# Rank rows of gate and up for four batches in one masked product, and attention steps written out

**Profile.** The page is one execution under the profiler, slowest core; times in us unless marked ns, Lnnn a source line. Parts: engine busy times, 40 slices in busy tenths (PEclk is TensorE's granted clock), DMA queues, the critical chain, the costliest instruction groups (busy, mean ns, idle before and its releaser), DMA issues. The chain is left out here.

```text
span 1416.3 us, 31654 instructions
## 1 busy us (share of the span) xinstructions
PE 1380.5 (97%) x7384; PEld 1159.6 (82%) x7384; DVE 975.2 (69%) x2066; ACT 858.6 (61%) x2193; POOL 623.5 (44%) x786
## 2 busy tenths in 40 slices
PE   6999999998999999999999999999999999999997
PEld 5788889976888888878888788788887888888885
DVE  5944455676777667787777687777766877776774
ACT  3232243456766667776666677766666766666663
POOL 3100000024555556655555565555555655555552
PEclk9999999999999999999999999999999999999999
DMA  6632224443122124232111233222213232222210
GB/s 184 205 132 78 78 94 141 164 148 105 53 54 57 54 54 144 82 91 54 53 54 54 82 113 91 78 56 55 54 54 111 86 114 61 64 53 56 54 53 15
DMA packets 128321, 119.62 MB, mean 84 GB/s; under 512 B 86921, under 2 KB 108554, under 8 KB 125242
## 3 DMA queue, kind: packets, MB, share of 16 engines
q1 hardware_dynamic: 119058, 80.24, 19.7%
q0 software_dynamic: 7984, 33.73, 7.4%
q10 hardware_dynamic: 1152, 4.19, 0.7%
HBM read 109.70 MB, written 12.71 MB: 86 GB/s over the span
## 5 line engine op out<-in xcount | busy, mean ns | idle before, releaser
L1360 ACT CAST pt_h<-ps 128x512 fp32r<-128x512 f32 x320 | 184.4, 587 | 227.4 <-PE ps L1007 222.8
L629 POOL TENSOR_SCALAR prob<-prob,rden 128x640 f32<-128x640 f32 x256 | 212.1, 834 | 242.5 <-DVE rden L1846 242.4
L1852 DVE TENSOR_TENSOR pt_l<-ps,pt_h 128x512 fp32r<-128x512 f32 x320 | 217.2, 687 | 135.2 <-ACT pt_h L1360 133.0
L1841 DVE CUSTOM_DVE_ANT_0 ps<-ps,mask,rs_q 128x640 f32<-128x640 f32 x256 | 226.6, 885 | 22.6 <-PE ps L991 20.0
L1354 ACT ACTIVATE prob<-ps,negmax 128x640 f32<-128x640 f32 x256 | 205.5, 804 | 60.2 <-DVE negmax L1841 58.2
L1007 PE MATMUL ps<-ident,prob 128*128 128x128 f32 x1280 | 182.9, 273 | 0.0
L1007 PEld LDWEIGHTS ps<-ident,prob 128*128 128x128 f32 x1280 | 154.6, 141 | 25.5 <-POOL prob L629 0.6
L732 PE MATMUL ps<-w_h,x_hl 128*128 128x512 f32 x384 | 159.1, 414 | 3.3 <-DVE acc L1864 1.8
L734 PE MATMUL ps<-w_h,x_hl 128*128 128x512 f32 x384 | 150.9, 393 | 0.0
L733 PE MATMUL ps<-w_l,x_hl 128*128 128x512 f32 x384 | 150.2, 391 | 0.0
L623 POOL TENSOR_TENSOR part_s<-q_raw,turn 128x512 f32<-128x512 f32 x62 | 80.2, 1294 | 109.3 <-ACT q_raw L1329 109.3
(11 more groups left out here) (261 smaller groups left out, 3321.7 us busy)
## 6 DMA issues: line engine op xcount, KB each, us to landing
kc<-in_k_cache SPq DMA_DIRECT2D x512, 32.0 KB, 1.7
vc<-in_v_cache SPq DMA_DIRECT2D x512, 32.0 KB, 1.7
x_hl<-x_scratch POOLq DMA_DIRECT2D x30, 512.0 KB, 3.9
w_raw<-in_w SPq DMA_DIRECT2D x8, 1024.0 KB, 5.0
turn<-turn_scratch SPq DMA_DIRECT2D x31, 256.0 KB, 2.7
w_raw<-in_wq POOLq DMA_DIRECT2D x6, 1024.0 KB, 5.6
w_raw<-in_wo POOLq DMA_DIRECT2D x6, 1024.0 KB, 5.9
w_gu<-in_w_gu SPq DMA_DIRECT2D x11, 512.0 KB, 3.8
```

The lines of the kernel that those rows point to most:

```text
L629: pool.tensor_scalar(prob[s][:, h], prob[s][:, h], rden[:, s, h:h + 1], 1.0, ALU.mult, ALU.mult).then_inc(prob_ready, 1)
L1360: act_e.copy(pt_h[(s + t) % 2][:], ps[:, PT[t % 2]]).then_inc(pt_high, 1)
L1841: dve.tensor_tensor_reduce(x, x, mask[par][:], rs_q[:, s, h:h + 1], 3.4e38, ALU.add, ALU.min, negmax[:, s, h:h + 1]).then_inc(masked, 1)
L1852: dve.tensor_tensor(pt_l[x][:], ps[:, PT[t % 2]], pt_h[x][:].bitcast(F32), ALU.subtract).then_inc(pt_low, 1)
```

**Timings so far.**

| what | value |
| --- | --- |
| time, median of 3 runs (lowest to highest) | 1414.1 us (1414.02 to 1415.69) |
| the profiled execution's own time | 1417.97 us |
| span of the profile | 1416.3 us |
| busy: PE, PEld, DVE, ACT, POOL | 97%, 82%, 69%, 61%, 44% |
| PE busy from 0 to 35 us | 23.03 of 35.00 us |
| PE busy from 35 to 66 us | 30.22 of 31.00 us |
| PE busy from 66 to 180, from 180 to 290 us | 114.00 of 114.00, 110.00 of 110.00 us |
| PE busy from 343 to 410.6 us (the first two steps) | 67.39 of 67.60 us |
| PE busy from 290 to 343 us (granted clock 0.94) | 44.51 of 53.00 us |
| PE's first product | 9.45 us |
| instruction queues q8 and q14 | 51 and 76 packets, 0.84 and 0.62 MB |

**Computes.**

```python
def L1(x, ...):                        # gated MLP with one adapter (rank 16) per batch
    def lora_add(base, inp, A, B):
        Ab, Bb = A[0][lora_indices], B[0][lora_indices]
        t = jnp.einsum('bri,bni->bnr', Ab, inp)
        return base + jnp.einsum('bor,bnr->bno', Bb, t) * 0.5
    gate = lora_add(jnp.einsum('bnh,fh->bnf', x, W_gate), x, A_gate, B_gate)
    up = lora_add(jnp.einsum('bnh,fh->bnf', x, W_up), x, A_up, B_up)
    act = jax.nn.silu(gate) * up
    return lora_add(jnp.einsum('bnf,hf->bnh', act, W_down), act, A_down, B_down)

x = x + L0(x, ...)   # x W^T, 8 experts of rank 16, the two best by gated logits
x = x + L1(x, ...)   # above; F = 1376, D = 512
x = x + L2(x, ...)   # one 512 x 512 matrix per batch, picked by index
x = x + L3(x, ...)   # attention: 32 query heads, 8 key heads of 128, 512 paged keys + 128 new, RMS norm, rope
# x: (8, 128, 512) float32
```

**Change tried.**

- The rank rows of gate and up for four batches are now one product: the columns are gate or up, batch and rank (128 in all), in three split products for each of four pieces, 512 tokens wide. VectorE keeps the rows of the token's own batch (`own_four`), ScalarE and VectorE split them into high and low, and products with selecting matrices (`sel_h`, `sel_l`) copy them to the three stacked places that the gate/up rank products read.
- The first half's rank rows stand after the seventh base product of the first layer, the second half's between the first gate/up products. The transposes of h stand after four base products instead of three, and the tables for rope are made partly by GpSimd.
- The down adapter's rank rows are laid out three times in the same way, so that one product for each batch takes the place of three.
- The steps of the attention and their loads are written out; the loops over them and the semaphore increments of `settle` are gone. The loops of the gate/up tiles stay on TensorE, ScalarE and VectorE.
- Loads are in another order: the first layer's small matrices come first, the adapters' rows after the first layer's weights.

```diff
-    a_pair = {n: y.take(n, [P, KD, PAIRS, COPIES, 2 * R]) for n in ("a_gate", "a_up")}
+    ar_h, ar_l = (y.take(f"ar_{n}", [P, 2, KD, 2, 4, R], F32R) for n in "hl")
+    sel_h, sel_l = (Region(r_arena + at_s * KB // 4, 2 * KB).take(f"sel_{n}", [P, 4, COPIES, 2 * R], F32R) for n, at_s in (("h", 121), ("l", 127)))
...
-            step(0, 0, 0, 0)
-            step(1, 1, 1, 0)
-            with eng.Fori(1, NB // 2 - 1) as c:
-                step(2 * c, 0, None, 0)
-                step(2 * c + 1, 1, None, 0)
-            with eng.Fori(1, BLOCKS) as k:
-                for phase in range(-2, 2):
-                    step(NB * k + phase, phase % 2, phase, k)
-                with eng.Fori(1, NB // 2 - 1) as c:
-                    step(NB * k + 2 * c, 0, None, k)
-                    step(NB * k + 2 * c + 1, 1, None, k)
-            step(STEPS - 2, 0, None, BLOCKS)
-            step(STEPS - 1, 1, None, BLOCKS)
+            for n in range(STEPS):
+                near = n % NB if n % NB < 2 else n % NB - NB
+                blk = (n + 2) // NB
+                if near >= -2 and blk < BLOCKS:
+                    step(n, n % 2, near, blk)
+                else:
+                    step(n, n % 2, None, blk)
...
+            sp.dma_start(aw[:], a["aw"]).then_inc(aw_loaded, 16)
             sp.dma_start(ids[:], a["ids"]).then_inc(rows_loaded, 16)
-            sp.dma_start(aw[:], a["aw"]).then_inc(aw_loaded, 16)
             for q in range(PAIRS):
                 sp.dma_start(xa[:, q], a["x"][q]).then_inc(x_loaded[q], 16)
             sp.dma_start(w0[:], a["w0"]).then_inc(w0_loaded, 16)
             sp.wait_ge(rows_loaded, 16)
             rows = [sp.value_load(ids[0:1, b:b + 1], min_val=0, max_val=15) for b in range(NB)]
+            sp.wait_ge(w0_loaded, 16)
             for b in range(NB):
-
-                row = rows[b]
-                for name, dst in (*a_raw.items(), ("a_down", a_down)):
-                    sp.dma_start(dst[:, b], a[name][ds(row, 1)].rearrange("o p k r -> (o p) k r")).then_inc(lora_loaded, 16)
-                sp.dma_start(b_down[b * R:(b + 1) * R, :], a["b_down"][ds(row, 1)].rearrange("o r f -> (o r) f")
-                             ).then_inc(lora_loaded, 16)
+                for name, dst in a_raw.items():
+                    sp.dma_start(dst[:, b], a[name][ds(rows[b], 1)].rearrange("o p k r -> (o p) k r")).then_inc(lora_loaded, 16)
...
-            with sp.Fori(1, STEPS // 2) as c:
-                load_step(2 * c, 0)
-                load_step(2 * c + 1, 1)
+            for m in range(2, STEPS):
+                load_step(m, m % 2)
...
-            pool.memset(td_pad[:], 0.0).then_inc(td_zero, 1)
-            pool.wait_ge(lora_loaded, 16 * 4 * NB)
-
-            for name, dst in a_pair.items():
-                for c in range(COPIES):
-                    for half in range(2):
-                        pool.tensor_scalar(dst[:, :, :, c, half * R:(half + 1) * R],
-                                           a_raw[name][:].rearrange("p (q o) k r -> p o k q r", o=2)[:, half],
-                                           1.0, 1.0, ALU.mult, ALU.mult).then_inc(rows_laid, 1)
+            columns = ident[:].rearrange("p (q n) -> p q n", n=2 * R)
+            pool.tensor_scalar(sel_h[:, :, 0], columns, 1.0, 1.0, ALU.mult, ALU.mult).then_inc(rows_laid, 1)
+            pool.tensor_scalar(sel_h[:, :, 2], columns, 1.0, 1.0, ALU.mult, ALU.mult).then_inc(rows_laid, 1)
+            pool.tensor_scalar(sel_l[:, :, 1], columns, 1.0, 1.0, ALU.mult, ALU.mult).then_inc(rows_laid, 1)
+            pool.tensor_scalar(sel_h[:, :, 1], columns, 0.0, 0.0, ALU.mult, ALU.mult).then_inc(rows_laid, 1)
+            pool.tensor_scalar(sel_l[:, :, 0], columns, 0.0, 0.0, ALU.mult, ALU.mult).then_inc(rows_laid, 1)
+            pool.tensor_scalar(sel_l[:, :, 2], columns, 0.0, 0.0, ALU.mult, ALU.mult).then_inc(rows_laid, 1)
+            pool.wait_ge(x_loaded[1], 16)
+            for dst, name in ((len_i, "lens"), (lang_i, "lang")):
+                pool.dma_start(dst[:], a[name].partition_broadcast(P)).then_inc(ids_loaded, 16)
+            pool.dma_start(inv_f[:], a["inv_f"].partition_broadcast(P)).then_inc(ids_loaded, 16)
+            pool.dma_start(norm_w[:, 0, :], a["q_norm"].partition_broadcast(P)).then_inc(ids_loaded, 16)
+            pool.dma_start(norm_w[:, 1, :], a["k_norm"].partition_broadcast(P)).then_inc(ids_loaded, 16)
+            pool.wait_ge(lora_loaded, 16 * 2 * NB)
+
+            for hf in range(2):
+                for g, raw in enumerate(a_raw.values()):
+                    rows = raw[:, 4 * hf:4 * hf + 4].rearrange("p b k r -> p k b r")
+                    pool.tensor_scalar(ar_h[:, hf, :, g], rows, 1.0, 1.0, ALU.mult, ALU.mult).then_inc(pool_step, 1)
+                    pool.wait_ge(pool_step, 2 + 2 * hf + g + 1)
+                    pool.tensor_tensor(ar_l[:, hf, :, g], rows, ar_h[:, hf, :, g].bitcast(F32), ALU.subtract).then_inc(rows_laid, 1)
+            pool.wait_ge(sin_ready, 2)
+            ct, st = tables[2:4]
+            lo, hi = (norm_w[:, 1, n * 64:(n + 1) * 64].unsqueeze(1).to_broadcast([P, NB, 64]) for n in range(2))
+            pool.tensor_tensor(ct[:, :, 0:64], trig[:, 1], lo, ALU.mult)
+            pool.tensor_tensor(ct[:, :, 64:128], trig[:, 1], hi, ALU.mult)
+            pool.tensor_tensor(st[:, :, 0:64], trig[:, 0], lo, ALU.mult)
+            pool.tensor_tensor(st[:, :, 64:128], trig[:, 0], hi, ALU.mult).then_inc(pool_step, 1)
+            pool.wait_ge(pool_step, 7)
+            pool.tensor_scalar(st[:, :, 64:128], st[:, :, 64:128], -1.0, 1.0, ALU.mult, ALU.mult).then_inc(tables_ready, 1)
...
+            pool.wait_ge(lora_loaded, 16 * (3 * NB + 1))
+            high, low = slice(0, 2 * 2 * R), slice(2 * 2 * R, STACK)
+            pool.tensor_scalar(bd[high], bd_raw[high], 1.0, 1.0, ALU.mult, ALU.mult).then_inc(down_laid, 1)
+            for n in range(2):
+                pairs = slice(2 * n, 2 * n + 2)
+                pool.tensor_scalar(bd_round[low], bd_raw[low, pairs], 1.0, 1.0, ALU.mult, ALU.mult).then_inc(pool_step, 1)
+                pool.wait_ge(pool_step, 8 + n)
+                pool.tensor_tensor(bd[low, pairs], bd_raw[low, pairs], bd_round[low].bitcast(F32), ALU.subtract).then_inc(down_laid, 1)
+                pool.wait_ge(down_laid, 2 + n)
+            pool.wait_ge(up_done, 2 * FT)
+            pool.memset(td_pad[:], 0.0).then_inc(down_laid, 1)
...
-            for n in range(3):
+            for n in range(4):
                 base(n)
             pe.wait_ge(consts_ready, 1)
             turn_h(0)
             turn_h(1)
-            base(3)
+            base(4)
             pe.wait_ge(w0_low, KD + 1)
-            for n in range(4):
+            for n in range(5):
                 low_rank(n)
-            for n in range(4, 2 * KD):
+            RANK_BANK, COPY_BANK = (3, 5), (7, 4)
+
+            def rank_rows(hf):
+                pe.wait_ge(rows_laid, 6 + 2 * hf + 2)
+                to = ps[:, RANK_BANK[hf]]
+                rh, rl = (x[:, hf].rearrange("p k g b r -> p k (g b r)") for x in (ar_h, ar_l))
+                pe.wait_ge(x1_high, hf + 1)
+                for k in range(KD):
+                    pe.matmul(to, rh[:, k], x1_h[:, hf, k], start=k == 0, stop=False)
+                    pe.matmul(to, rl[:, k], x1_h[:, hf, k], start=False, stop=False)
+                pe.wait_ge(x1_low, hf + 1)
+                for k in range(KD):
+                    mm = pe.matmul(to, rh[:, k], x1_l[:, hf, k], start=False, stop=k == KD - 1)
+                mm.then_inc(t_full, 1)
+
+            def copy_rows(hf):
+                pe.wait_ge(t_low, hf + 1)
+                for g in range(2):
+                    wait(pe, t_ready, 2 * hf + g - 1)
+                    for q in range(2):
+                        to, cols = ps[0:STACK, COPY_BANK[g], pair_cols(q)], slice(2 * q, 2 * q + 2)
+                        for n, (sel, t) in enumerate(((sel_h, t_h), (sel_l, t_l))):
+                            mm = pe.matmul(to, sel[:, 2 * g + q].rearrange("p c n -> p (c n)"), t[:, cols].rearrange("p b t -> p (b t)"),
+                                           start=n == 0, stop=n == 1)
+                    mm.then_inc(t_copied, 1)
+
+            for n in range(5, 2 * KD):
                 base(n)
+                if n == 6:
+                    rank_rows(0)
                 low_rank(n)
-
-
-            pe.wait_ge(x1_ready, 2 * KD)
-            for n, (name, bank) in enumerate((("a_gate", 4), ("a_up", 6))):
-                pe.wait_ge(rows_laid, 2 * COPIES * (n + 1))
-                for q in range(PAIRS):
-                    for k in range(KD):
-                        mm = pe.matmul(ps[0:STACK, bank + q // 2, pair_cols(q % 2)],
-                                       a_pair[name][:, k, q].rearrange("p c r -> p (c r)"), xb[:, q // 2, k, pair_cols(q % 2)],
-                                       start=k == 0, stop=k == KD - 1)
-                    if q % 2 == 1:
```

(214 more changed lines are left out.)

41 lines of the change are left out of this document (10 added, 31 removed).

**Outcome.** Change in run time: -0.84%.

The changed kernel took 1402.6 us (median of 4, 1402.34 to 1403.22) against 1414.32 us (median of 4) of the kernel before: ratio 0.9916, 95% interval 0.9902 to 0.9930, 11.7 us less. The profiled execution of the kernel before had taken 1417.97 us, 3.7 us over its median, so the two traces differ by more than the medians: their spans by 15.7 us.

| place | before, us | after, us | difference |
| --- | --- | --- | --- |
| TensorE's first product | 9.45 | 6.37 | -3.1 |
| first transpose of x1, behind the first gate/up tile | 77.91 | 70.85 | -7.1 |
| first down product | 200.9 | 193.8 | -7.1 |
| first low part of an attention output | 343.0 | 334.7 | -8.3 |
| last low part of an attention output | 1407.8 | 1393.7 | -14.1 |

The account below looks back on a forecast made before the run. TensorE was taken to bound the kernel where the change acts. Rank rows -7.7, third layer -3.7 and attention -2 sum to -13.4 us, so about 1401 us, range 1393 to 1409.

Parts of the forecast that it names:

- 7.7 us for the rank rows: Gate and up rank rows stage: -6.6 - 1.8 - 0.8 + 1.5 = -7.7 us net.
- 3.7 for the down adapter: Third layer: two of three 512-column products go for each of eight batches, 16 x 0.232 = 3.7 us off a busy TensorE.
- 2 for the written-out attention: Attention steps written out: short waits at the changes of weights go, 2 us.
- the second half's chain: Rank rows through VectorE, with two transfers by ScalarE: the second half arrives 1 to 2 us late, priced at +1.5 us.
- the forecast's terms would have given 9.2: Rank rows stage, gains without the late chain: 6.6 us of TensorE work, 1.8 and 0.8 us of waits.
- 6.6 were expected: TensorE work on the rank rows: 14.1 us of old products replaced by 7.5 us, so 6.6 us go.
- 2.6 were: TensorE's waits: 1.8 us before the transposes of h and 0.8 us before the rank products go.
- the 7.5 us that were forecast: New rank-row products on TensorE: 24 x 0.232 + 16 x 0.12 = 7.5 us.
- The wait for the gates: Transposes of h waited 1.83 us for VectorE; a fourth base product before them was to cover that.
- a rival of 20 us for fetching written-out code: Attention: fetching twenty written-out step bodies stalls TensorE 1 us each, 1423 us in all; given little (slower overall 0.06).

Follow-up runs that it names:

- two kernels edited only behind the first 78 us: Changed kernel with the down adapter's product issued three times, 1404.43 us; changed kernel with only the attention's inner loops put back, 1404.38 us.

**Why the prediction was right, and which of its terms were not.**

**The main cause.** Of the 11.7 us, 5.3 come from writing out the attention's outer loop: with nothing else changed the kernel before took 1409.2 us against 1414.5. The rest, 6.6 us, arose mostly in the first 78 us. The first transpose of x1, which stands behind the first layer and the first gate/up tile, moved from 77.9 us (77.4 in a second trace of the old code) to 70.9 us, and stood at 71.6 to 73.2 us in three more traces of the new code. Two parts make this up. The order of the first loads is worth 0.8 to 2.6 us: with it put back the kernel took 1405.2 us, against 1402.6 for the changed kernel and 1404.4 for two kernels edited only behind the first 78 us. The remade rank rows are worth 2.8 to 4.0 us between the first product and that transpose (68.46 us before, 64.48 to 65.64 in the four traces). A last 0.8 us come from the down adapter. How the 6.6 us divide was read from traces; the rank rows have no run of their own.

**The total was right, in part by luck.** The forecast was 1401 us, from 7.7 us for the rank rows, 3.7 for the down adapter and 2 for the written-out attention. Measured were 2.8 to 4.0, 0.8, and 5.3; and 0.8 to 2.6 for the loads, which it did not price. Two terms too big, one too small and one left out cancelled.

**The rank rows: the chain through VectorE was under-sized.** The forecast let the second half's chain (low part, mask, high copy, low part, copies) arrive 1 to 2 us late. TensorE waited 3.07 us for it and then ran some 3 us at a low clock; in the changed kernel's trace eight copying products there took 0.21 us each instead of 0.12. The cause is four rope-table products that stood in VectorE's order ahead of the masking, two of them stretched from 0.69 to 1.77 us while GpSimd made tables of its own. With them moved behind, the wait was gone, the clock stayed at 1.00, and the stage took 60.7 us, 7.8 less than before. Without a late chain the forecast's terms would have given 9.2: TensorE's busy time between the two marks fell by 5.1 us (65.16 to 60.06) where 6.6 were expected, and its idle time by 2.7 (3.30 to 0.60) where 2.6 were. The 40 new products themselves took about the 7.5 us that were forecast (0.23 and 0.12 us each); where the other 1.5 us went was not followed. The wait for the gates, which the forecast took to be covered by a fourth base product, kept 1.15 us in the changed kernel's trace and nothing to 0.85 us in others with that code; why it varies is open.

**The down adapter: busy was not bound.** The forecast took 3.7 us off because TensorE showed no idle time. But the way round from one adapter product to the next, some 9.4 us of VectorE (residual, low parts, weights, low part of x2) and then the adapter's products, takes 12.55 us, and TensorE's other work happened to just fill it. With one product for three the period stayed at 12.58 us and a gap opened ahead of the adapter's products; with the product issued three times it stayed at 12.57 and the gap closed. The first and the last period of the stage are worth 0.8 us together (88.6 to 87.8 us over the eight batches, and 88.6 with the product issued three times). A shorter chain on VectorE, which should set the saving free, was not tried.

**The written-out attention: the loss was at the loop's restart.** The forecast saw TensorE busy throughout inside the loops, gave 2 us for short waits at changes of weights, and held against it a rival of 20 us for fetching written-out code. The stretch that it read lay ahead of the first restart of the outer loop. The plain steps are 33.6 us in a loop or written out, and with only the inner loops put back the attention was as fast (1058.8 us from the first to the last output against 1059.0). What costs is the jump back to the head of the outer loop's body, eight steps of code: GpSimd stood for 3.48 us behind it and the step took 35.82 us for 33.64. The work inside that body is not the cause, for with all loops put back its first pass, before any jump back, took no longer than written out (68.49 against 68.44 us for two steps). Put back into the changed kernel, the loops cost 10.2 us: there TensorE itself stood for 2.58 us between two products without a wait between them, ran at 0.62 of its clock after it, and nine instruction packets were on the queues in 18 us. The rival has it the wrong way round: the code that ran straight on showed no such stall. The Trainium skill, Runtime: NRT & Kernel Launch, section Instruction fetch mechanics, says that prefetch is sequential and that a taken branch to a target outside the present window has to fetch it before execution goes on. The traces agree as far as they go: a stall of 2.58 us behind the long jump, none at the jump over two steps. That fetching is what TensorE and GpSimd stood for is inferred; the traces show only that they waited for nothing else on record.

**What stays open.** Why the same loops cost 5.3 us in the kernel before and 10.2 in the changed one is not settled. Part of the difference is scatter: against the two kernels of 1404.4 us it is 8.4 and not 10.2, and the attention's stretch in the traces differs by 7.2 us in the kernel before and by 7.8 in the changed one. Another part is TensorE's own stall, 2.3 and 2.6 us at the two restarts in the second and about 0.6 us in the first; which place in the code decides that was not tried.

**What to carry to other kernels.**

Before pricing work taken off an engine that shows no idle time, follow the other engines' chain round one period of the stage: if it closes in the same time, the saving becomes a wait. Judge loops by the steps just behind the jump back of the longest body and not by the mean step: bodies of two steps cost nothing visible here, a body of eight steps cost 2 to 5 us on the step behind each return. Before calling a difference of 2 us the worth of an edit, look whether kernels that leave that place alone differ as much. When an engine's work is moved, see what else stands ahead of the new chain in its order.

**What the runs showed of the hardware that was not expected.**

- Behind a restart of the eight-step loop body engines stood still where the profile shows nothing that they waited for: TensorE for 2.31 and 2.58 us between two products without a wait between them, GpSimd for 3.31 us at the second of these restarts, and for 3.48 and 3.53 us in the kernel before.
- VectorE's products of two SBUF tables took 1.77 us instead of 0.69 while GpSimd multiplied tables. One of GpSimd's took 3.35 us instead of 1.31, beside VectorE's low part of x1 (two SBUF inputs as well) both with and without the tables there. The Trainium skill, SBUF — State Buffer, section Who interferes with whom, states that a VectorE instruction with two SBUF inputs contends with a GpSimd instruction that reads SBUF; the trace agrees.
- TensorE's granted clock fell from its upper level of 2.4 GHz to the lower of 1.2 behind waits of 2.58 us (0.62 in the next window of 4 us), 3.07 us (0.53 in a window of 2 us) and 3.48 us (0.50 from 326 to 330 us in the kernel before), and stayed at 1.00 behind one of 2.31 us; the place of the fall moved from kernel to kernel. The last 12 products were busy 4.60 us in one profile and 3.02 in another, so a stage's gain of 1.5 us can be hidden or feigned by the clock at the end.
- The same code at the start gave a first product at 6.4 to 7.6 us in different executions: differences of 1 to 2 us between single traces of this kernel mean nothing by themselves.
